# Laying weights and transposed x out so that each load moves one run per partition

## The edit

In DRAM the weights and xt are stored as pieces of 128 partitions by one contiguous run; WQ, WK and WV in SBUF are laid out piece by piece too. The host's rearrangement is outside the measured time. The runs of one transfer, in DRAM, go from 1 KB to 8 KB (WK, WQ), from 2 KB to 16 KB (WV, chunks of xt; 8 KB for the halves of the first chunk) and from 4 KB to 32 KB (WO, W8). The bytes, the order of transfers, the waits and the matmuls stay.

```diff
-    xt_h = nc.dram_tensor("xt", [BPC, D, S], F32, kind="ExternalInput")
-    wq_h = nc.dram_tensor("wqt", [D, D], F32, kind="ExternalInput")
...
+    xt_h = nc.dram_tensor("xt", [NCH, 128, 4096], F32, kind="ExternalInput")
+    wq_h = nc.dram_tensor("wqt", [4, 128, 2048], F32, kind="ExternalInput")
+    wk_h = nc.dram_tensor("wkt", [4, 128, 2048], F32, kind="ExternalInput")
+    wv_h = nc.dram_tensor("wvt", [2, 128, 4096], F32, kind="ExternalInput")
+    wo_h = nc.dram_tensor("wot", [1, 128, 8192], F32, kind="ExternalInput")
+    w8_h = nc.dram_tensor("w8t", [1, 128, 8192], I32, kind="ExternalInput")
...
-                    lhs = [W[:, kk * 1024 + i * 128:kk * 1024 + i * 128 + 128]
+                    w0 = (i // 2) * 2048 + (i % 2) * 128
+                    lhs = [W[:, w0 + kk * 256:w0 + kk * 256 + 128]
...
-                    rhs = [WV[:, kk * 1024 + dc * 512:
-                              kk * 1024 + dc * 512 + 512] for kk in range(8)]
+                    rhs = [WV[:, dc * 4096 + kk * 512:
+                              dc * 4096 + kk * 512 + 512] for kk in range(8)]
...
-            def weights(w_h, W, c0, c1, done):
+            def weights(w_h, W, j, cols, done):
                 eng.dma_start(
-                    ap(W, c0, (8192, 128), (1024, 8), (1, c1 - c0)),
-                    ap(w_h, c0, (D, 128), (128 * D, 8), (1, c1 - c0))
+                    ap(W, j * cols, (8192, 128), (1, cols)),
+                    ap(w_h, j * 128 * cols, (cols, 128), (1, cols))
                 ).then_inc(done, 16)
...
             def x_turned(dst, g, k0, k1, done):
                 eng.dma_start(
-                    ap(dst, k0 * 512, (4096, 128), (512, k1 - k0), (1, 512)),
-                    ap(xt_h, b * D * S + k0 * 128 * S + qc * 512,
-                       (S, 128), (128 * S, k1 - k0), (1, 512))
+                    ap(dst, k0 * 512, (4096, 128), (1, (k1 - k0) * 512)),
+                    ap(xt_h, g * 128 * 4096 + k0 * 512, (4096, 128),
+                       (1, (k1 - k0) * 512))
                 ).then_inc(done, 16)
```

More of the change, by code:

```diff
@@ L1116, in _ @@
             p = Once(eng)
-            def weights(w_h, W, c0, c1, done):
+            def weights(w_h, W, j, cols, done):
                 eng.dma_start(
-                    ap(W, c0, (8192, 128), (1024, 8), (1, c1 - c0)),
-                    ap(w_h, c0, (D, 128), (128 * D, 8), (1, c1 - c0))
+                    ap(W, j * cols, (8192, 128), (1, cols)),
+                    ap(w_h, j * 128 * cols, (cols, 128), (1, cols))
                 ).then_inc(done, 16)
             def x_turned(dst, g, k0, k1, done):
-                b, qc = g // 4, g % 4
                 eng.dma_start(
-                    ap(dst, k0 * 512, (4096, 128), (512, k1 - k0), (1, 512)),
-                    ap(xt_h, b * D * S + k0 * 128 * S + qc * 512,
-                       (S, 128), (128 * S, k1 - k0), (1, 512))
+                    ap(dst, k0 * 512, (4096, 128), (1, (k1 - k0) * 512)),
+                    ap(xt_h, g * 128 * 4096 + k0 * 512, (4096, 128),
+                       (1, (k1 - k0) * 512))
                 ).then_inc(done, 16)
             x_turned(XT0, 0, 0, 4, x0a_sem)
-            weights(wk_h, WK, 0, 256, wk_sem[0])
+            weights(wk_h, WK, 0, 2048, wk_sem[0])
             x_turned(XT0, 0, 4, 8, x0b_sem)
-            weights(wq_h, WQ, 0, 256, wq_sem[0])
+            weights(wq_h, WQ, 0, 2048, wq_sem[0])
             for j in range(1, 4):
-                weights(wk_h, WK, 256 * j, 256 * j + 256, wk_sem[j])
-                weights(wq_h, WQ, 256 * j, 256 * j + 256, wq_sem[j])
+                weights(wk_h, WK, j, 2048, wk_sem[j])
+                weights(wq_h, WQ, j, 2048, wq_sem[j])
             for j in range(2):
-                weights(wv_h, WV, 512 * j, 512 * j + 512, wv_sem[j])
+                weights(wv_h, WV, j, 4096, wv_sem[j])
             x_turned(XT1, 1, 0, 8, xt_sem)
-            weights(wo_h, WO, 0, 1024, wo_sem)
-            weights(w8_h, W8, 0, 1024, w8_sem)
+            weights(wo_h, WO, 0, 8192, wo_sem)
+            weights(w8_h, W8, 0, 8192, w8_sem)
             eng.iota(IOT[:, :], [[1, 128]],
@@ L1241, with pieces @@
     global _NC_CACHE
+    def pieces(w, n):
+        w = np.asarray(w).reshape(8, 128, n, D // n)
+        return np.ascontiguousarray(w.transpose(2, 1, 0, 3).reshape(
+            n, 128, 8 * D // n))
     x = np.ascontiguousarray(np.asarray(L0_attn_x, dtype=np.float32))
-    xt = np.ascontiguousarray(np.swapaxes(x, 1, 2))
-    wqt = np.ascontiguousarray(np.asarray(L0_attn_WQ, np.float32).T)
-    wkt = np.ascontiguousarray(np.asarray(L0_attn_WK, np.float32).T)
-    wvt = np.ascontiguousarray(np.asarray(L0_attn_WV, np.float32).T)
-    wot = np.ascontiguousarray(np.asarray(L0_attn_WO, np.float32).T)
-    w8t = np.ascontiguousarray(np.asarray(L0_ffn_w_int8, np.int32).T)
+    xt = np.swapaxes(x, 1, 2).reshape(NCORE, BPC, 8, 128, 4, 512)
+    xt = xt.transpose(0, 1, 4, 3, 2, 5).reshape(NCORE, NCH, 128, 4096)
+    wqt = pieces(np.asarray(L0_attn_WQ, np.float32).T, 4)
+    wkt = pieces(np.asarray(L0_attn_WK, np.float32).T, 4)
+    wvt = pieces(np.asarray(L0_attn_WV, np.float32).T, 2)
+    wot = pieces(np.asarray(L0_attn_WO, np.float32).T, 1)
+    w8t = pieces(np.asarray(L0_ffn_w_int8, np.int32).T, 1)
     wsc = np.asarray(L0_ffn_weight_scale, np.float32).reshape(1, 1)
@@ L1259 @@
             "x": np.ascontiguousarray(x[c * BPC:(c + 1) * BPC]),
-            "xt": np.ascontiguousarray(xt[c * BPC:(c + 1) * BPC]),
+            "xt": np.ascontiguousarray(xt[c]),
             "wqt": wqt, "wkt": wkt, "wvt": wvt, "wot": wot,
```

## The program it belongs to

```python
Q, K, V = (split_heads(x @ W.T, 16) for W in (WQ, WK, WV))     # x: 16 x 2048 x 1024
scores = jnp.where(causal, jnp.einsum('bhqd,bhkd->bhqk', Q, K) / jnp.sqrt(dk), NEG)
e = jnp.exp(scores - m)
out = jnp.einsum('bhqk,bhkd->bhqd', e / e.sum(-1), V)
x = layernorm(x + out @ WO.T)
x_q = activation_quant(simple_rms_norm(x))                      # 8 bits per row
x = layernorm(x + jnp.einsum('bsd,od->bso', x_q, w_int8 * weight_scale) + bias)
```

## Baseline

| what | value |
|---|---|
| time, median of 3 runs (lowest to highest) | 974.26 us (973.99 to 975.16) |
| time of the profiled execution | 973.92 us |
| its span on the slowest core | 972.4 us |
| TensorE matmul busy | 919.7 us (95%) |
| ScalarE, VectorE, GpSimd busy | 677.5, 534.5, 225.1 us |
| queue of the GpSimd loads (counted in bf16 as written) | 20,816 packets, 18.88 MB, 14.6% of 16 engines' span |
| all other DMA (x, y, transposes) | 78,768 packets, 50.88 MB, 20.3% |
| DMA share in the first four of 40 slices | 9 tenths or more |

### One profiled run, no edit

The page is one execution under the profiler, slowest core; times in us unless marked ns, Lnnn a source line. Parts: engine busy times, 40 slices in busy tenths (PEclk is TensorE's granted clock), DMA queues, the critical chain, the costliest instruction groups (busy, mean ns, idle before and its releaser), DMA issues.

```text
span 972.4 us, 23999 instructions; the slowest of 8 cores (969.8 to 972.4 us)
## 1 busy us (share of the span) xinstructions
PE 919.7 (95%) x8713; PEld 418.9 (43%) x8713; DVE 534.5 (55%) x1292; ACT 677.5 (70%) x701; POOL 225.1 (23%) x297
## 2 busy tenths in 40 slices
PE   2999999999999989999999999999999999999986
PEld 1444444444444434333444444444444444445542
DVE  0111188636884247653138737863587525777884
ACT  0146666777777699899744566676787779988951
POOL 5024322321212121211122322232121211122220
PEclk9999999999999999999999999999999999999998
DMA  9999441420143041221144241142323210123221
GB/s 120 151 181 208 56 66 34 132 75 12 30 112 94 15 55 44 72 61 50 36 63 66 77 142 23 34 135 72 50 34 104 66 50 12 33 50 101 85 59 67
DMA packets 99698, 71.28 MB, mean 73 GB/s; under 512 B 70656, under 2 KB 89088, under 8 KB 99584
## 3 DMA queue, kind: packets, MB, share of 16 engines
q1 hardware_dynamic: 78768, 50.88, 20.3%
q0 software_dynamic: 20816, 18.88, 14.6%
HBM read 55.05 MB, written 16.78 MB: 74 GB/s over the span
## 4 chain that ended last, share of the span: by engine, by line
PE 78%; DVE 5%; DMA 5%; ACT 4%; issue 3%; DVEq 2%; POOL 1%; POOLq 0%; SPq 0%; ACTq 0%
PE ps L817 47%; PE ps L871 16%; PE ps L837 15%; DMA WV<-wvt 4%; ACT PT L927 4%; DVE OS L996 2%; DMA QT<-QB 1%; DVEq L1056 1%; DVE SM L1057 1%; DVE SM L992 0%; DVE Z L968 0%; DVE Z L976 0%; DVE SM L1066 0%; POOL WK L1119 0%; POOL WQ L1119 0%
## 5 line engine op out<-in xcount | busy, mean ns | idle before, releaser
L927 ACT ACTIVATE PT<-ps,SM 128x1024 bf16<-128x1024 f32 (+2 forms) x576 | 588.7, 1065 | 153.8 <-PE ps L837 151.7
L1166 POOL TENSOR_TENSOR PT<-PT,MASK 128x256 bf16<-128x256 bf16 (+1 forms) x192 | 159.1, 836 | 495.5 <-ACT PT L927 495.3
L871 PE MATMUL ps<-VX,PT 128*128 128x65 bf16 x4352 | 233.3, 194 | 11.6 <-DVE OS L996 10.9
L871 PEld LDWEIGHTS ps<-VX,PT 128*128 128x128 bf16 x4352 | 178.1, 97 | 153.1 <-issue 110.1
L837 PE MATMUL ps<-QO,KT 64*128 64x512 bf16 (+2 forms) x1744 | 191.8, 300 | 7.6 <-ACT PT L927 5.8
L817 PE MATMUL ps<-XT,WK 128*128 128x512 bf16 x512 | 128.8, 382 | 17.3 <-DMA XT<-xt 17.3
L817 PE MATMUL ps<-W,QT 128*128 128x512 bf16 x512 | 135.7, 382 | 4.8 <-DMA QT<-QB 3.8
L817 PE MATMUL ps<-WO,QO 128*128 128x512 bf16 x512 | 135.5, 378 | 3.5 <-issue 2.5
L837 PEld LDWEIGHTS ps<-QO,KT 64*128 64x128 bf16 x1744 | 59.2, 94 | 181.9 <-issue 176.9
L817 PE MATMUL ps<-XT,WQ 128*128 128x512 bf16 x512 | 129.8, 380 | 0.0
L817 PE MATMUL ps<-WV,XT 128*128 128x512 bf16 x512 | 126.0, 378 | 0.9 <-DMA WV<-wvt 0.9
(11 more groups left out here) (55 smaller groups left out, 584.3 us busy)
## 6 DMA issues: line engine op xcount, KB each, us to landing
Z<-x SPq DMA_DIRECT2D x32, 512.0 KB, 4.2
y<-Z SPq DMA_DIRECT2D x31, 512.0 KB, 2.7
XT<-xt POOLq DMA_DIRECT2D x7, 1024.0 KB, 11.7
WK<-wkt POOLq DMA_DIRECT2D x4, 512.0 KB, 20.8
WQ<-wqt POOLq DMA_DIRECT2D x4, 512.0 KB, 24.1
WV<-wvt POOLq DMA_DIRECT2D x2, 1024.0 KB, 40.7
WO<-wot POOLq DMA_DIRECT2D x1, 2048.0 KB, 68.8
W<-w8t POOLq DMA_DIRECT2D x1, 2048.0 KB, 81.7
```

The costliest lines, as they stand in the source:

```text
L871: mm = eng.matmul(ps[:, o0:o0 + 65], PT[:, p0:p0 + 128], VX[:, v0:v0 + 65], start=(n0 + j == 0 and not (one and s_)), stop=(n0 + j == tota ...
L927: eng.activation(dst, src, AF.Exp, bias=EB, scale=0.125).then_inc(exp_sem, 1)
L1166: eng.tensor_tensor(blk, blk, msk, ALU.mult).then_inc(mask_sem, 1)
```

## Timing with the edit

New time over old: 0.9979, so close to no change.

The changed kernel took 972.68 us (median of 12 runs) and the kernel before 974.66 us (12 runs). The ratio is 0.9979, with a 95% interval of 0.997 to 0.9989: faster by 0.2%, about 2.0 us.

A forecast was written before the change was run, and what follows sets the result against it. The prediction took TensorE, 95% busy, to bound the kernel, so only its waits for loads at the start could shrink: 1.4 us plus 0.9 us, 2.3 us in sum, giving 972.0 us, range 969.5 to 975.5.

The forecast's parts named there:

- an earlier first matmul: At the start: TensorE waits 17.3 us for the first chunk of xt and should start some 1.4 us earlier.
- the WV wait: After K and Q: TensorE waits 0.9 us for WV, which then comes in time, gaining another 0.9 us.
- 0.5 us from faster issues: Ahead of the last half of xt's first chunk: fewer descriptors take about 0.5 us out of issues of 0.91 to 0.97 us.
- 8 ns per run: Loads before the first matmul: 128 runs per engine at 8 ns give 1.0 us, nearly all of which goes.
- The way to the other side: Five later xt loads: long runs delay transposes, 1 us more each, costing 5 us, net 977 us; chance of slower 0.15.

## Afterwards

### Why the prediction was right, and where a step of it was not

**The main cause.** WK and WQ are loaded in four pieces each, and WV in two halves behind them on the same queue. With short runs, the pieces (1 KB read, 512 B written per packet) filled the queue in front of WV, so the first half of WV landed at 48.0 us and TensorE, done with K and Q, waited for it on all eight cores (0.4 to 1.8 us, 1.3 on average). With one 8 KB run per partition, the six pieces after the first WQ piece arrived in 18.6 us and not 20.8 (6.29 MB: 303 to 339 GB/s as read), the half of WV at 44.0 us, and the wait was gone. With WK and WQ alone laid out anew the kernel already took 0.9982 of the time before (0.9973 to 0.9991; the full change 0.9979). With everything but them laid out anew it took 0.9999. Earlier issues are not the reason: with every load from the third on issued 1.8 us later, the half of WV still landed at 44.1 us. What the first scores gain reaches the end: they came 2.1 us earlier, the result is 2.0 us, and in a variant where they came 5.4 us later the cores' spans grew by 5.8 us.

**The size: right, by a different split, and partly by luck.** The forecast of 972.0 us was a sum of 2.3 us: 1.4 from an earlier first matmul and 0.9 from the WV wait. The measured time is 972.7. The first matmul gave 0.7 us in the mean of eight cores, and waits after it 1.4: the WV wait of 1.3 and small waits for WQ on two cores. The forecast had the WV wait from the slowest core alone, which had one of the smaller ones (0.9 us). So one term was 0.7 us too high and the other about 0.5 too low, and the errors nearly cancel.

**The step that failed: 0.5 us from faster issues.** Of the earlier start, 0.5 us was to come from quicker issues ahead of the second half of the first chunk of xt, the load that releases TensorE. GpSimd's issues did fall from 0.9 to about 0.55 us. But transfers queue, and this one stands third: it was issued at 2.8 us, while the second landed at 12.2. When it and all later loads were issued 1.8 us later, the first matmul moved by 0.1 us, and the ratio to the kernel before was 0.9974.

**The term that was mis-sized: 8 ns per run.** The forecast priced a run at 8 ns and a KB at 46 ns of one DMA engine, from the rates of WK and WQ (1 KB runs, 300 GB/s) and of the second half of WV (2 KB runs, 323 GB/s) on one core. That foretells 349 GB/s for 8 KB runs (16 engines at 8 + 8 x 46 ns), and 339 were measured. But the near hit is in part luck. In the mean of eight cores the second half of WV came 6.1 us behind the first in the kernel before, 344 GB/s; the same fit on the means (303 and 344) gives 13 ns per run and foretells an estimated 383 GB/s. The rate did not go on rising with the run: with 2 KB runs it was already 344, and with 16 KB runs that half took 6.6 us. So the price per run did not hold for runs that were already 2 KB: with long xt and WV rows behind short WK and WQ pieces, the first WV half landed at 47.8 us and not earlier. In engine time the long packets are 20% cheaper per MB, but short ones overlapped in an engine (113% of the engines' time against 97%), so about half of the saving did not show as time; this reading comes from the sums and was not tested by a run. The Trainium skill, "DMA: Bandwidth & Descriptors", Specifications, gives 512 B as the least transfer for line rate and about 358 GB/s as an HBM limit per core. The trace differs on the first, with 10% of the arrival time still to gain above 512 B written. On the second, the six pieces stayed below it on every core (at most about 350 GB/s), though on one core of the kernel before the second half of WV came 5.5 us behind the first, which would be 379 GB/s; that HBM was what bound the 339 GB/s is not shown.

**How the two halves of the sum depend on each other.** An earlier start is worth nothing while WV is late. With contiguous DRAM rows but short packets the first matmul came 0.6 us earlier, V still began at 47.9 us (48.1 before), and the ratio was 1.0002. The WV half of the sum hardly needs the other: with WK and WQ alone in long runs the first matmul stayed at 16.5 us, and 1.6 of the 2.1 us at the first scores were there. How much of the 0.7 us of earlier start is real stays open: single profiles gave means of 15.8 to 16.1 us with long xt rows (four kernels) and 16.5 us with short ones (two kernels), on cores that differ by up to 2.5 us.

**The way to the other side did not happen.** The forecast's rival was that long packets hold up the DMA transposes, with 1 us more around each later load of xt. TensorE's waits for turned quantized rows went from 3.8 to 3.6 us in the mean of eight cores. Something of the kind does occur, where nobody waits. Transfers issued between 62 and 120 us, slowest core of the kernel before (KB each, median us to landing; Z<-x is a load of x):

```profile
Z<-x SPq DMA_DIRECT2D x4, 512.0 KB, 13.9
...
BIAS<-bias SPq DMA_DIRECT2D x1, 512.0 KB, 20.6
...
QO<-OS SPq DMA_TRANSPOSE x2, 19.9
```

and kernel after:

```profile
Z<-x SPq DMA_DIRECT2D x4, 512.0 KB, 30.4
...
BIAS<-bias SPq DMA_DIRECT2D x1, 512.0 KB, 34.0
QO<-QT SPq DMA_TRANSPOSE x4, 2.7
QO<-OS SPq DMA_TRANSPOSE x2, 25.7
```

Beside WO and W8 in packets of 16 KB, x took 30.4 us to land where it took 13.9 beside packets of 2 KB. It belongs to these rows: with WK and WQ alone in long runs the first four loads of x landed in 8 to 18 us, as before. WO came 11 us sooner (70.2 against 81.0 us, means of eight cores), some of it because what stood in front of it was done sooner. The Trainium skill, "DMA: Bandwidth & Descriptors", Queues, rings and completion order, says that an engine takes turns between queues packet by packet, where its packet can hold several of the runs that the profile counts as packets. The trace agrees in that the queue with longer packets got more: between 62 and 75 us the DMA records of the slowest core have 117 packets of 16 KB on the queue of GpSimd beside 91 of 4 KB on the other, where before there were 691 of 2 KB beside 313 of 4 KB. On that core x is first read at 122 us and had landed by 97, so it cost nothing.

### What to carry to other kernels

Find the load that TensorE waits for last, and shorten the transfers that stand in front of it in the queue; its own layout and its issue time may not matter. A run has to be contiguous on both sides: rearranging DRAM alone left the packets as short as before and gained nothing. Going from 512 B to 4 KB written per packet gave 10% of arrival time here, and going from 1 KB or 2 KB upward gave nothing in time, so change the layout of the tensors with the shortest runs first. With all eight cores reading, the rate here ended near 340 GB/s.

### What the runs showed of the hardware that was not expected

**A drain on GpSimd waits for the load in front of it.** In a variant of the changed kernel with an iota (a small instruction, done in 0.26 us) and a drain behind each of the first two loads, the next issue came at 9.31 us, after 6.75 us of idle time, when that load had landed at 8.7 us; the one after it came at 16.03 us, when the second load had landed at 15.5 us (same core). On each of the eight cores the third load was issued 0.6 us after the second had landed. The two drains moved the first matmul from 15.8 to 21.4 us and the time to 979.71 us.

**The end of the run carries its own noise.** Windows of 4 us near the end, slowest core of the kernel before (time and length, busy time of PE, PEld, DVE, ACT, POOL, then granted clock, DMA share and GB/s):

```profile
956.00:960.00 4.00, 1.97 (x10) 0.69 (x7) 1.75 (x3) 0.17 (x1) 0.00 (x0) 1.00 0.33 66
960.00:964.00 4.00, 3.94 (x11) 1.53 (x12) 0.63 (x1) 0.00 (x0) 0.00 (x0) 0.57 0.00 0
```

TensorE was half idle, and then worked mostly at the lower of its levels, 1.2 GHz. This fall, while it still had work, was on five of eight cores in the profile before, on two in the one after, and on seven in that of the kernel with all later issues 1.8 us later, whose ratio was the best (0.9974), so it isn't tied to the change. The other cores of the kernel after had such a fall at 341 to 344 us instead. From first scores to the end the cores of the kernel after took 908.2 us without the late fall and 910.5 with it; in the kernel before it was 908.6 and 909.8. The difference, 1.2 to 2.3 us, is about as much as the effect under study, and the reason why single profiles of the slowest core can't size it.
